# Reordering the steps of a first routing and of a merged routing-attention-routing stage

### What does this kernel compute?

```python
x = L0_attn_x                                             # (1, 4096, 256)
x = x + _L0_attn_ref(_layernorm(x), ...)                  # 4 layers, not touched
x = x + _L0_ffn_ref(_layernorm(x), ...)                   # first routing, 8 experts
x = x + _L1_attn_ref(_layernorm(x), ...)                  # gated product
x = x + _L1_ffn_ref(_layernorm(x), ...)                   # second routing, 8 experts

def _L0_ffn_ref(x, router_w, router_b, expert_w, expert_b):
    probs = softmax(xt @ router_w + router_b)
    gate, idx = max(probs), argmax(probs)                 # one expert of 8 for each token
    return gate * (xt @ expert_w[idx] + expert_b[idx])    # 256 -> 256

def _L1_attn_ref(x, u_w, u_b, v_w, v_b, o_w, o_b, t_zero, t_pos):
    xn = x / (rms(x) + 1e-8)
    u = silu(xn @ u_w.T + u_b)                            # 256 -> 512
    v = silu(xn @ v_w.T + v_b)
    y = toeplitz_causal(v, t_zero, t_pos)                 # sequence length 1 here: y = t_zero * v
    return (u * y) @ o_w.T + o_b + x

def _L1_ffn_ref(x, Wr, br, ln_g, ln_b, W1, b1, W2, b2):
    gates, idx = top-1 of softmax(xt @ Wr + br)
    h = relu((layernorm(xt) * ln_g + ln_b) @ W1[idx] + b1[idx])    # 256 -> 1024
    return gates * (h @ W2[idx] + b2[idx])                # 1024 -> 256
```

### Which lines change?

In the first routing TensorE's step now takes the counts of chunk k-2, then the logits of chunk k-1, then the turn of chunk k; before, the turn came first and the counts last. In the merged stage `turn_b` of chunk k-1 moves into step k, between `uv` 5 and `uv` 6 of chunk k-2, with its evictions and subtractions; `ranks_c` and `place` of the second routing move one step later, behind two `uv` products, ahead of the projection; `turn_c` moves ahead of `uv` 2. ScalarE, VectorE and GpSimd follow the new order: ScalarE does the first two activations ahead of `rows_b` and the update of `x1` at the end of its step, GpSimd does `small_b` first. The results of the second routing have three places (`pay2`) in place of two. To make room for it, `y_0` and `gd` go (`l0` writes straight into `x1`, `tables` works in `ge`), and some constants move into memory that the last expert's weights take over, whose load waits for the second tables. The diff is cut to its core:

```diff
@@ -858,12 +863,11 @@
...
         uv_whole = shared("uv_whole", 2, EH, D1)
-        pay2 = sb("pay2", 2, CT, PAY)
+        pay2 = sb("pay2", 3, CT, PAY)
         in1 = sb("in1", CT, PAY1)
...
         rows_b = sb("rows_b", CT, E)
-        y_0 = sb("y_0", 2, E)
 
@@ -1084,20 +1083,20 @@
             pe.wait_ge(s["rw_in"], 16 * 5)
             pe.wait_ge(s["consts_in"], 16 * 4)
             for k in range(NC + 2):
-                if k < NC:
-                    pe.wait_ge(s["rows_a"], k + 1)
-                    after(pe, s["evac_a"], k)
-                    turn(lambda t: rows_a[:, k % 2, t, :], CT, "turned_a")
+                if 0 <= k - 2 < NC:
+                    c = k - 2
+                    pe.wait_ge(s["picked_a"], c + 1)
+                    after(pe, s["part_a"], c)
+                    ranks(bank[3], CT, "ranks_a")
                 if 0 <= k - 1 < NC:
                     c = k - 1
                     pe.wait_ge(s["evac_a"], c + 1)
                     after(pe, s["expd_a"], 2 * c - 1)
                     logits(0, bank[2], xt_a[:, c % 2], CT, "logits_a")
-                if 0 <= k - 2 < NC:
-                    c = k - 2
-                    pe.wait_ge(s["picked_a"], c + 1)
-                    after(pe, s["part_a"], c)
-                    ranks(bank[3], CT, "ranks_a")
+                if k < NC:
+                    pe.wait_ge(s["rows_a"], k + 1)
+                    after(pe, s["evac_a"], k)
+                    turn(lambda t: rows_a[:, k % 2, t, :], CT, "turned_a")
 
             def turn_b(c):
                 pe.wait_ge(s["rows_b"], c + 1)
@@ -1177,21 +1176,22 @@
 
             pe.wait_ge(s["tables"], 1)
             pe.wait_ge(s["at_in"], 16 * 6)
-            for k in range(NCH + 4):
+            for k in range(NCH + 5):
                 u = k - 2
                 if on(u):
-                    turn_b(u)
                     uv(u, 0)
                     uv(u, 1)
+                if on(k - 5):
+                    ranks_c(k - 5)
                 if on(k - 3):
                     project(k - 3)
                 if on(k):
                     xs0(k, 0)
+                if on(k - 4):
+                    turn_c(k - 4)
                 if on(u):
                     uv(u, 2)
                     uv(u, 3)
-                if on(k - 4):
-                    turn_c(k - 4)
                 if on(k):
                     y0(k, 0)
                 if on(u):
@@ -1201,13 +1201,13 @@
...
                     logits_c(k - 4)
+                if on(k - 1):
+                    turn_b(k - 1)
                 if on(u):
...
                     y0(k, 1)
-                if on(k - 4):
-                    ranks_c(k - 4)
 
@@ -1314,12 +1314,8 @@
...
                 if on(u):
-                    n = P * tiles_of(u)
-                    act.wait_ge(s["turned_b"], u + 1)
-                    after(act, s["u_pe"], 8 * (u - 1))
-                    for e in range(EH):
-                        ins = A(rt_hi[:, u % 2, e, 0:n], bank[e][:, 0:n], ACT.Copy)
-                    ins.then_inc(s["hi_b"], 1)
+                    silu(u, 0)
+                    silu(u, 1)
                 if on(k - 1):
@@ -1328,14 +1324,6 @@
...
                     ins.then_inc(s["rows_b"], 1)
-                    act.wait_ge(s["rows_b"], c + 1)
-                    for t in range(tiles_of(c)):
-                        i = CT * c + t
-                        ins = A(x1[:, c % 4, t, :], x1[:, c % 4, t, :], ACT.Identity, scale=sc[2][:, i:i + 1], bias=sc[3][:, i:i + 1])
-                    ins.then_inc(s["ahead"], 1)
-                if on(u):
-                    silu(u, 0)
-                    silu(u, 1)
                 if on(k):
@@ -1355,6 +1343,14 @@
...
                     evac_0(k, 1)
+                if on(k - 1):
+                    c = k - 1
+                    n = P * tiles_of(c)
+                    act.wait_ge(s["turned_b"], c + 1)
+                    after(act, s["u_pe"], 8 * (c - 1))
+                    for e in range(EH):
+                        ins = A(rt_hi[:, c % 2, e, 0:n], bank[e][:, 0:n], ACT.Copy)
+                    ins.then_inc(s["hi_b"], 1)
                 if on(u):
@@ -1363,6 +1359,13 @@
...
                     A(ex[:, 0:n, :], lg[:, 0:n, :], ACT.Exp).then_inc(s["expd_c"], 1)
+                if on(k - 1):
+                    c = k - 1
+                    act.wait_ge(s["rows_b"], c + 1)
+                    for t in range(tiles_of(c)):
+                        i = CT * c + t
+                        ins = A(x1[:, c % 4, t, :], x1[:, c % 4, t, :], ACT.Identity, scale=sc[2][:, i:i + 1], bias=sc[3][:, i:i + 1])
+                    ins.then_inc(s["ahead"], 1)
 
@@ -1490,17 +1493,17 @@
...
             for k in range(NCH + 5):
+                if on(k - 1):
+                    small_b(k - 1)
+                if on(k - 2):
+                    add_ob(k - 2)
                 if on(k - 5):
...
                     for t in range(tiles_of(c)):
-                        send(order2, pay2[:, c % 2, t, :], dest_2, CT * c + t, "sent_c")
-                if on(k - 1):
-                    add_ob(k - 1)
+                        send(order2, pay2[:, c % 3, t, :], dest_2, CT * c + t, f"sent_c{c % 3}")
                 if on(k - 3):
                     small_c(k - 3)
-                if on(k):
-                    small_b(k)
 
@@ -1508,6 +1511,8 @@
...
             for e in range(NX // 2, NX):
+                if e == NX - 1:
+                    pool.wait_ge(s["tables"], 2)
                 load(pool, e, "w_late")
@@ -1657,19 +1663,18 @@
...
                 dve.wait_ge(s["y0_pe"], 2 * c + i + 1)
-                after(dve, s["l0_dve"], pair_slots(c, i)[0])
+                after(dve, s["o_dve"], c - 3)
                 for n in pair_slots(c, i):
                     e = dve.value_load(owner_i[0][0:1, n:n + 1], min_val=0, max_val=NX - 1)
-                    ins = V.tensor_tensor(y_0[:, n % 2, :], bank[5][:, E * (n % 2):E * (n % 2) + E],
+                    ins = V.tensor_tensor(x1[:, c % 4, n % CT, :], bank[5][:, E * (n % 2):E * (n % 2) + E],
                                           eb[:, bass.ds(e, 1), :].rearrange("p x n -> p (x n)"), ALU.add)
...
                 dve.drain()
-                after(dve, s["o_dve"], c - 3)
                 for n in pair_slots(c, i):
                     now = in1[:, n % CT, :]
-                    V.scalar_tensor_tensor(out=x1[:, c % 4, n % CT, :], in0=y_0[:, n % 2, :], scalar=now[:, E + 2:E + 3],
+                    V.scalar_tensor_tensor(out=x1[:, c % 4, n % CT, :], in0=x1[:, c % 4, n % CT, :], scalar=now[:, E + 2:E + 3],
                                            in1=now[:, 0:E], op0=ALU.mult, op1=ALU.add).then_inc(s["l0_dve"], 1)
@@ -1684,37 +1689,35 @@
...
                 dve.wait_ge(s["o_pe"], c + 1)
-                after(dve, s["sent_c"], 16 * CT * (c - 1))
-                after(dve, s["turned_c"], c - 1)
+                after(dve, s[f"sent_c{c % 3}"], 16 * CT * (c // 3))
+                after(dve, s["turned_c"], c + 1 - 3)
                 if c == 0:
...
                     t0, t1 = 2 * b, min(2 * b + 2, tiles_of(c))
-                    ins = V.tensor_tensor(pay2[:, c % 2, t0:t1, E:2 * E], x1[:, c % 4, t0:t1, :],
+                    ins = V.tensor_tensor(pay2[:, c % 3, t0:t1, E:2 * E], x1[:, c % 4, t0:t1, :],
                                           bank[6 + b][:, 0:E * (t1 - t0)].rearrange("p (t e) -> p t e", e=E), ALU.add)
                 ins.then_inc(s["o_dve"], 1)
-                stats(lambda t: pay2[:, c % 2, t, E:2 * E], lambda t: mv_c[:, CT * c + t, :], tiles_of(c), stat_c).then_inc(s["moments_c"], 1)
+                stats(lambda t: pay2[:, c % 3, t, E:2 * E], lambda t: mv_c[:, CT * c + t, :], tiles_of(c), stat_c).then_inc(s["moments_c"], 1)
 
...
                     i = CT * c + t
-                    ins = V.tensor_scalar(pay2[:, c % 2, t, 0:E], pay2[:, c % 2, t, E:2 * E], mv_c[:, i, 0:1], cc[1][:, i:i + 1],
+                    ins = V.tensor_scalar(pay2[:, c % 3, t, 0:E], pay2[:, c % 3, t, E:2 * E], mv_c[:, i, 0:1], cc[1][:, i:i + 1],
                                           ALU.subtract, ALU.mult)
...
             dve.wait_ge(s["at_in"], 16 * 6)
-            for k in range(NCH + 4):
+            for k in range(NCH + 5):
                 u = k - 2
-                if on(u):
-                    n = P * tiles_of(u)
-                    dve.wait_ge(s["hi_b"], u + 1)
-                    for e in range(EH):
-                        ins = V.tensor_tensor(rt_lo[:, u % 2, e, 0:n], bank[e][:, 0:n], rt_hi[:, u % 2, e, 0:n].bitcast(F32), ALU.subtract)
-                    ins.then_inc(s["lo_b"], 1)
                 if on(k - 4):
                     norm_c(k - 4)
+                if on(k - 5):
+                    c = k - 5
+                    place(c, bank[5], tiles_of(c), "c", dest_2[:, CT * c:CT * c + tiles_of(c)],
+                          pay2[:, c % 3, 0:tiles_of(c), 2 * E:2 * E + 1], True)
                 if on(k - 3):
@@ -1725,18 +1728,21 @@
...
```

(41 more changed lines are left out.)

### What does the profiler show before the change?

The page is one execution under the profiler, slowest core; times in us unless marked ns, Lnnn a source line. Parts: engine busy times, 40 slices in busy tenths (PEclk is TensorE's granted clock), DMA queues, the critical chain, the costliest instruction groups (busy, mean ns, idle before and its releaser), DMA issues. The chain is left out here.

```text
span 2627.7 us, 30121 instructions
## 1 busy us (share of the span) xinstructions
PE 2201.6 (84%) x8896; PEld 1607.0 (61%) x8897; DVE 1676.1 (64%) x2805; ACT 1265.3 (48%) x2183; POOL 1463.6 (56%) x1133
## 2 busy tenths in 40 slices
PE   4568999999999999999999999623378878399998
PEld 2235766767667677676676767523256667266775
DVE  3688889889898888888988885122134444322222
ACT  4446566566666665666656652211144443033332
POOL 2786787877878868778778772234223443311111
PEclk9679999999999999999999999755589888699999
DMA  5211111121111121121131110141221110431110
GB/s 158 88 44 41 56 33 52 57 66 45 51 52 57 34 71 57 41 68 33 41 89 40 42 47 9 58 113 43 71 81 61 45 39 29 153 99 52 49 46 27
DMA packets 113320, 153.62 MB, mean 58 GB/s; under 512 B 31468, under 2 KB 70144, under 8 KB 112641
## 3 DMA queue, kind: packets, MB, share of 16 engines
q1 hardware_dynamic: 104480, 126.71, 16.3%
q0 software_dynamic: 8704, 25.28, 2.7%
HBM read 82.37 MB, written 25.56 MB: 41 GB/s over the span
## 5 line engine op out<-in xcount | busy, mean ns | idle before, releaser
L420 PE MATMUL bank<-mp_w,hid 128*128 128x256 f32 x2048 | 452.3, 379 | 0.0
L341 PE MATMUL bank<-xt,at_w 128*128 128x512 f32 x768 | 379.3, 633 | 56.2 <-DVE cosv L673 53.6
L420 PEld LDWEIGHTS bank<-mp_w,hid 128*128 128x128 f32 x2048 | 388.7, 190 | 54.4
L747 DVE TENSOR_TENSOR double<-double,tu 128x1024 f32<-128x1024 f32 x320 | 391.9, 1225 | 15.3 <-DVE double L747 1.8
L341 PEld LDWEIGHTS bank<-xt,at_w 128*128 128x128 f32 x768 | 148.8, 201 | 244.7 <-issue 143.9
L468 ACT ACTIVATE cosv<-bank,bt 128x512 f32<-128x512 f32 x192 | 130.8, 681 | 309.4 <-PE bank L341 296.8
L531 ACT ACTIVATE hid<-bank,fcb 128x512 f32<-128x512 f32 x256 | 173.4, 689 | 148.8 <-PE bank L401 148.3
L399 PE MATMUL bank<-xt_hi,fc_hi 128*128 128x512 f32 x512 | 214.8, 420 | 18.4 <-ACT hid L531 9.9
L401 PE MATMUL bank<-xt_hi,fc_lo 128*128 128x512 f32 x512 | 200.4, 392 | 0.0
L400 PE MATMUL bank<-xt_lo,fc_hi 128*128 128x512 f32 x512 | 199.9, 390 | 0.0
L483 ACT ACTIVATE xn<-x,nb,rs 128x256 f32<-128x256 f32 x256 | 132.4, 588 | 124.7 <-POOL nb L576 124.7
(11 more groups left out here) (223 smaller groups left out, 4910.0 us busy)
## 6 DMA issues: line engine op xcount, KB each, us to landing
rol<-ring SPq DMA_DIRECT2D x96, 448.0 KB, 3.4
filt<-c_filter SPq DMA_DIRECT2D x32, 512.0 KB, 4.0
w_all<-L_ffn_W SPq DMA_DIRECT2D x8, 1024.0 KB, 7.0
w_all<-L_ffn_W POOLq DMA_DIRECT2D x8, 1024.0 KB, 7.0
rol<-ring SPq DMA_DIRECT2D x192, 32.0 KB, 3.0
in<-order SPq DMA_DIRECT2D x39, 130.0 KB, 2.1
last<-order SPq DMA_DIRECT2D x39, 129.0 KB, 2.1
last<-order SPq DMA_DIRECT2D x39, 128.0 KB, 2.1
```

Of the source, the lines that this page charges most:

```text
L341: mm = pe.matmul(C[i % 2], at_w[:, k, j, P * e:P * e + P], xt1[:, k, :], start=(k == 0), stop=(k == EH - 1))
L420: mm = pe.matmul(D[b][:, t * E:(t + 1) * E], hid[:, f, at:at + P], mp_w[:, f, :], start=False, stop=(t == 1 and f == FC - 1))
L747: V.tensor_tensor(o, i0, i1, f).then_inc(s["ham_step"], 1)
```

### How long did it take before?

| | us |
|---|---|
| Median of 3 runs | 2630.05 |
| Lowest and highest | 2627.58 and 2631.15 |
| Profiled execution | 2629.56 |
| Its span | 2627.7 |

### What did the forecast say?

The prediction took TensorE's idling at each merged-stage step's head as the limit: of 86.6 us it took 70, plus 27 us in the first routing. That made 97 us, 2630 - 97 = 2533 us, range 2508 to 2573.

### Did it help?

Faster: a run takes 5.0% less time than it did.

The changed kernel takes 2497.26 us (median; 2495.22 to 2499.59), the kernel before, run beside it, 2629.23 us. The ratio is 0.9498 with a 95% interval of 0.9482 to 0.9515: 132 us faster, and 10.7 us under the low end of the range.

A forecast was written before the change was run, and what follows sets the result against it.

The forecast's parts named there:

- The waits and the clock: Merged stage, TensorE: waits for split rows 56.5 us and counts 12.1 us, plus slowly spaced products about 18 us; bound 86.6 us.
- the products' slow spacing: Merged stage: products 0.43 us apart after idling, later 0.23 us; estimated 2 us a step, about 18 us over nine.
- the allowance: Merged stage: ramp, drain and new small stalls keep some of the 86.6 us bound, so 70 us is taken.
- The third result place: Second routing's results: a third place only stops an older send from holding back a result; no time given to it.
- The strongest way to a slower kernel: Merged stage: turn waits mid-step for normalised rows, slow clock adds 20 us, routing wins nothing: 2650 us; slower given 0.04.
- The counts: Merged stage: counts ahead of a chunk's first product wait for VectorE, 12.1 us; moving them behind two products removes it.
- The first routing: First routing: place waits 34.2 us for counts queued behind turns and logits; 27 us of it taken as won.
- The loop through GpSimd, ScalarE and VectorE: First routing: sends, sums and exponentials still form a loop across three engines, so only 27 of 34.2 us is taken.

### Why the direction was right and the size too small

**What caused the 132 us.** In the merged stage TensorE waited in every step for rows that ScalarE and VectorE had only then begun to split, and ran slowly after the wait: behind 5.07 us of waiting the products of one step started 0.43 us apart (1.2 GHz, the lower level of TensorE's clock), later in the step 0.23 us (2.4 GHz, the higher). The change turns and splits the next chunk's rows one step ahead, with ScalarE's first activations no longer behind the next chunk's rows and with a third place for results. This let TensorE run through: between the first and the last start of the stage's products with `rt_lo` (the middle below) its idle time fell from 68.8 to 9.8 us, and nearly the same instructions took 22.0 us less at a mean granted clock of 0.99 in place of 0.87. Another 32.2 us came ahead of this stage, nearly all in the first routing, where the counts no longer queue behind turns and logits: VectorE's wait for them fell from 34.2 to 0.9 us.

The three parts in the merged stage hold each other up. Taking back the turn's place alone gave 2572.56 us, ScalarE's order alone 2561.39 us, the third place alone 2563.51 us; each brought the middle back to 309 to 314 us, where the whole change has 251.7 and the kernel before 332.8, with TensorE idle 46.1 to 55.7 us at a clock of 0.89 to 0.91. And the turn moved alone in the kernel before won only 29.8 us. These runs read as if a step lasts as long as the longest of its chains of waits: with any one of the three parts taken back, 57 to 62 of the 81.1 us that the middle had won are gone.

**The waits and the clock: right.** The prediction added the wait for the split rows (56.5 us), the wait for counts (12.1 us) and the products' slow spacing (an estimate of 18 us) to 86.6 us. Both waits went whole, and the middle was busy for 22.0 us less. With only the turn back at the head, the wait for split rows stood at 58.0 us again.

**The step that failed: the allowance.** The prediction kept back 16.6 us of its 86.6 for ramp (from the merged stage's first load to the first product with `rt_lo`), drain (from the last start of these products to the last stage's first load) and new small stalls, and took 70 us for the merged stage. The stage won 100.8 us: 13.7 in the ramp, 81.1 in the middle, 6.0 in the drain. Ramp and drain kept nothing of the sum and won time beyond it. New stalls did come, 8.5 us in the middle, 5.1 of them a single wait for normed rows. But the products' wait for activations, which the sum left out, fell from 7.2 to 1.2 us, and the busy time fell by 4 us more than estimated.

The ramp won 13.7 us. Of these, 7.0 are the first of the ten waits for split rows and stand in the sum; 6.7 do not. Before, the copy of the first chunk's rows stood on ScalarE behind the norming of chunk 2, which waited 6.24 us for its rows from DRAM; TensorE idled 6.97 us there:

```profile
1900.14 0.60 ACT L1294 ACTIVATE rows<-in 128x256 f32<-128x256 f32 x1 [6.24 <-DMA in<-order]
1900.64 1.06 ACT L1321 ACTIVATE rt_hi<-double 128x512 fp32r<-128x512 f32 x2
...
1903.08 0.80 PE L1131 MATMUL double<-rt_hi,uv_hi 128*128 128x512 f32 x1 [6.97 <-DVE rt_lo L1714]
```

With the turn at the head again the ramp took 52.2 us, with the whole change 40.4, before 54.1. The rule that ScalarE's, VectorE's and GpSimd's queues are strictly first in, first out is in the Trainium skill, "PSUM — Partial Sum Buffer", section "Engine vs sequencer instructions"; the trace agrees, here and with ScalarE's old order, where a ready activation stood 6.3 us behind normed rows and the work after them.

The drain won 6.0 us. With two result places it took 56.1 us in place of 48.0, with the turn back at the head 48.4: it hangs on the results' places, not on the turn.

**The third result place: misjudged.** The prediction gave it no term, as it "only stops an older send from holding back a result". The wait is just that, but without the third place it costs 66.3 us: a result waited up to 12.6 us for the sends of a chunk two before it. In the kernel before, with two places, VectorE waited like this once, for 7.0 us. That counts and sends now come a step later cannot be the whole reason: with the turn moved alone and counts and sends in their old order, VectorE waited 59.4 us for older sends too.

**The strongest way to a slower kernel: it did not come, but ScalarE's old order brings another wait in mid-step.** The prediction feared that the turn would wait in mid-step for rows that ScalarE norms only after two activations, and gave that case 2650 us. In no run does TensorE's turn wait for these rows in the merged stage. With ScalarE's old order, rows first, a wait did come in mid-step, of another kind: the products waited 50.2 us for the first activations, which stood behind rows for whose numbers ScalarE itself waited on GpSimd, and the kernel took 2561.39 us. The order that the prediction took for the danger is the one that protects the products.

**The counts: sized by the wait, not by what hangs on it.** They stood at 12.1 us; with only counts and destinations back at the step's end the kernel took 2517.92 us, 20.7 us more. The waits came back as 12.9 us more idle time in the middle, and brought 6.1 us more busy time there, at a clock of 0.97 in place of 0.99, and 2.1 us in the drain.

**The first routing: a little low.** The prediction took 27 of the 34.2 us for which VectorE waited for counts behind turns and logits. The stage's end came 32.2 us earlier, 1.6 us of it by an earlier start; with TensorE's old order there alone the kernel took 2530.68 us, 33.4 us more, and the 34.2 us of waiting were back. The loop through GpSimd, ScalarE and VectorE that was to keep some of it kept little: 30.6 of the 34.2 us were won.

Open: the last stage is 2.3 us longer after the change; over all eight kernels measured it took 336.3 to 339.7 us, and no run was made on that. No run takes back GpSimd's order or the place of `turn_c` alone, and none shows whether the three parts would be enough without the rest. Why two result places no longer suffice once the turn has moved is not shown either.

### What carries over to other kernels?

In a pipeline with one fixed order per engine, an operand that needs several engines belongs one step ahead of its use; then look at what those engines must finish first: here the turn moved alone won 29.8 us, and the whole change 132. A single part taken back shows whether it is needed, not what it is worth by itself: taking back the turn's place, the ScalarE order, the third place and the counts, each alone, costs 75.3, 64.1, 66.3 and 20.7 us, 226 us together, of a stage that won 100.8. When summing waits in the steady steps, look at the ramp and the drain for the same waits before you take anything off for them: here they won 19.7 us, 12.7 of it outside the sum.

### What did the runs show of the hardware?

The clock made waits dearer than they look: in the middle of the merged stage 59.0 us less idle time came with 22.0 us less busy time for nearly the same instructions, at a granted clock of 0.99 in place of 0.87. The first routing shows the limit of this: its granted clock is 0.50, the lower of the two levels (1.2 GHz), before and after, though TensorE is busy for 51.71 of the 120 us from 1680 to 1800 us now, against 48.75 of the 150 us from 1680 to 1830 us before.

With ScalarE's old order, a change of ScalarE's function in mid-step cost 1.31 us in all, from the end of the update at 2006.92 us to the start of the activation at 2008.23 us, 1.28 us of it the table load. The Trainium skill, "ScalarE: Activation LUTs", section "What ACT_TABLE_LOAD costs", puts the load at about 1283 ns, which the trace bears out, and adds a drain of about 1380 ns, of which this trace shows nothing; the measurement decides here.
